# GpSimd's residuals of the attention weights in two pieces of 256 columns

## What was changed

GpSimd's instruction for the residual of an even step becomes two, of columns 0 to 255 and 256 to 511, each with a semaphore of its own. TensorE waits for the first ahead of query block 0 and for the second ahead of query block 2. The residuals of VectorE, and the waits for them, stay as they were.

```diff
+        plo_first = sem("plo_first")
...
-                pe.wait_ge(plo_dve if low_by_dve(g) else plo_pool, lows_before(g))
+                if low_by_dve(g):
+                    pe.wait_ge(plo_dve, lows_before(g))
                 bank = o_ps[n % RING]
                 for q in range(QT):
                     c = slice(q * P, q * P + P)
+                    if not low_by_dve(g) and q % 2 == 0:
+                        pe.wait_ge(plo_pool if q else plo_first, lows_before(g))
                     nc.tensor.matmul(bank[:, q * VW:q * VW + 2 * D + 1], p_hi[:, r, c], v_sb[:, mt, u, 0:2 * D + 1],
...
                     pool.wait_ge(p_ready, g // 2 + 1)
-                    nc.gpsimd.tensor_tensor(p_lo[:, r, :], p_f[:, r, :], p_hi[:, r, :], ALU.subtract).then_inc(plo_pool, 1)
+                    for c, done in ((slice(0, HALF // 2), plo_first), (slice(HALF // 2, HALF), plo_pool)):
+                        nc.gpsimd.tensor_tensor(p_lo[:, r, c], p_f[:, r, c], p_hi[:, r, c], ALU.subtract).then_inc(done, 1)
```

## The computation

```python
def reference(x, w_qkv, w_proj, b_proj):          # x: (8, 384, 32, 32) float32
    h = groupnorm(x, groups=32, eps=1e-5)          # no affine part
    tokens = h.reshape(B, C, N).transpose(0, 2, 1) # N = 1024 tokens, C = 384
    q, k, v = split(tokens @ w_qkv.T)              # 8 heads of 48
    attn = softmax(einsum('bhnd,bhmd->bhnm', q, k) * 48 ** -0.5)
    out = einsum('bhnm,bhmd->bhnd', attn, v)
    out = merge_heads(out) @ w_proj.T + b_proj
    return x + out.transpose(0, 2, 1).reshape(B, C, H, W)
```

## The kernel as it stood

| what | before |
|---|---|
| time, median of 3 runs | 183.7 us (183.68 to 183.73) |
| time of the profiled execution | 183.24 us |
| its span, slowest core | 181.5 us (cores 179.7 to 181.5) |
| TensorE matmul, busy | 163.6 us (90%) |
| VectorE, busy | 144.9 us (80%) |
| ScalarE, busy | 130.9 us (72%) |
| GpSimd, busy | 102.6 us (57%) |
| `p_lo` by GpSimd, x64 | 76.6 us, mean 1199 ns |
| `p_lo` by VectorE, x64 | 55.8 us, mean 874 ns |
| granted TensorE clock | 0.998 of full speed |

### One profiled run, no edit

How to read it: one execution, slowest core, us unless ns; L and a number is a source line. 1 busy time by engine, 2 the same in 40 slices (tenths; PEclk the granted TensorE clock), 3 DMA queues, 4 the chain that set the end, 5 groups by cost and what they waited for, 6 DMA issues and landing times. The chain is left out here.

```text
span 181.5 us, 5038 instructions; the slowest of 8 cores (179.7 to 181.5 us)
## 1 busy us (share of the span) xinstructions
PE 163.6 (90%) x1936; PEld 100.5 (55%) x1936; DVE 144.9 (80%) x335; ACT 130.9 (72%) x214; POOL 102.6 (57%) x112
## 2 busy tenths in 40 slices
PE   0029999999999999999999999999999999999992
PEld 0028343465465656565667766665666655666550
DVE  0559887577497979789998989999999999957354
ACT  2028755585688899898798899998999998763210
POOL 7800006962244655548476656778778877989000
PEclk9999999999999999999999999999999999999999
DMA  4995004846540413130304400310220000000036
GB/s 140 220 322 184 0 0 92 195 87 123 142 86 20 98 32 70 22 69 2 90 2 90 88 16 0 77 28 2 56 45 4 0 6 0 4 0 4 2 120 227
DMA packets 12104, 12.55 MB, mean 69 GB/s; under 512 B 5808, under 2 KB 7344, under 8 KB 12080
## 3 DMA queue, kind: packets, MB, share of 16 engines
q1 hardware_dynamic: 12080, 12.23, 28.2%
HBM read 3.93 MB, written 1.57 MB: 30 GB/s over the span
## 5 line engine op out<-in xcount | busy, mean ns | idle before, releaser
L1063 POOL TENSOR_TENSOR p_lo<-p_f 128x512 f16<-128x512 f32 x64 | 76.6, 1199 | 43.9 <-ACT p_f L711 43.2
L711 ACT ACTIVATE p_f<-score_ps 128x1024 f32<-128x1024 f32 x64 | 65.8, 1031 | 6.2 <-PE score_ps L559 4.6
L874 DVE TENSOR_TENSOR p_lo<-p_f 128x512 f16<-128x512 f32 x64 | 55.8, 874 | 1.4 <-ACT p_f L711 1.4
L868 DVE CUSTOM_DVE_ANT_0 pair_max<-sm_ps,excess 128x512 bf16<-128x512 f32 x64 | 43.6, 681 | 2.7 <-issue 2.0
L734 ACT ACTIVATE excess<-sm_ps 128x512 f32<-128x512 f32 x64 | 38.5, 602 | 6.0 <-PE sm_ps L527 5.2
L574 PE MATMUL o_ps<-v_sb,p_f 128*128 128x97 f16 x512 | 40.4, 204 | 0.4
L574 PEld LDWEIGHTS o_ps<-v_sb,p_f 128*128 128x128 bf16 x512 | 36.7, 97 | 5.9 <-POOL p_lo L1063 1.7
L576 PE MATMUL o_ps<-v_sb,p_lo 128*128 128x49 f16 x512 | 39.5, 184 | 0.0
L576 PEld LDWEIGHTS o_ps<-v_sb,p_lo 128*128 128x128 f16 x512 | 36.3, 96 | 0.7
L549 PE MATMUL score_ps<-q_head,k_head 50*128 50x512 f16 x128 | 25.0, 377 | 0.7 <-DMA q_head<-max_col 0.7
L554 PE MATMUL score_ps<-q_head,k_head 48*128 48x512 f16 x128 | 25.0, 376 | 0.0
(11 more groups left out here) (137 smaller groups left out, 274.5 us busy)
## 6 DMA issues: line engine op xcount, KB each, us to landing
q_head<-qk SPq DMA_DIRECT2D x12, 192.0 KB, 3.8
k_head<-qk SPq DMA_DIRECT2D x12, 192.0 KB, 3.4
p_f<-w_qkv_t SPq DMA_DIRECT2D x3, 576.0 KB, 10.0
x_res<-x SPq DMA_DIRECT2D x6, 256.0 KB, 5.8
out<-x_res SPq DMA_DIRECT2D x6, 256.0 KB, 2.1
wp_st<-w_proj_t SPq DMA_DIRECT2D x1, 576.0 KB, 11.5
q_head<-max_col SPq DMA_DIRECT2D x32, 1.0 KB, 2.0
q_head<-qk SPq DMA_DIRECT2D x4, 128.0 KB, 2.5
```

The source lines that it names most:

```text
L711: nc.scalar.activation(p_f[:, r:r + 2, :].rearrange("p r n -> p (r n)"), score_all[:, b * HALF:(b + 2) * HALF], ACT.Exp, scale=SCALE)\
L868: nc.vector.tensor_tensor_reduce(pair_max[:, k % 2, :], sm_ps[1][:], excess[:, k % 2, :], 1.0 / SHIFT_UNIT, LEAST, ALU.add, ALU.max, max_c ...
L874: nc.vector.tensor_tensor(p_lo[:, r, :], p_f[:, r, :], p_hi[:, r, :], ALU.subtract).then_inc(plo_dve, 1)
L1063: nc.gpsimd.tensor_tensor(p_lo[:, r, :], p_f[:, r, :], p_hi[:, r, :], ALU.subtract).then_inc(plo_pool, 1)
```

## On the chip

Change in run time: +0.72%.

The changed kernel is slower: the ratio to the kernel before is 1.0072, with a 95% interval of 1.0047 to 1.0098, which on 183.7 us is 185.0 us (1.3 us more; 184.6 to 185.5). The median of all its 13 executions, 185.91 us, is higher because six of them ran at some 200 us with a lower TensorE clock on some cores, and the ratio leaves such executions out. The profiled execution took 184.3 us, and the mean span of its 8 cores is 181.9 us, against 180.7 us before.

The account below looks back on a forecast made before the run. The prediction took TensorE and VectorE as both nearly full, and GpSimd as not the bound. It added 0.3 us for TensorE's waits and 0.3 us for VectorE to 183.7 us, giving 184.3 us, range 183.2 to 185.8 us.

Parts of the forecast that it names:

- VectorE, not GpSimd: From 135 to 150 us: VectorE busy 14.73 of 15 us, GpSimd 11.83, so GpSimd is not the bound.
- a GpSimd piece of 256 columns: GpSimd's even-step residual: a piece about 0.65 us, both 1.30 us; first 0.39 us sooner, last 0.26 us later.
- the 16 us forecast: GpSimd over the whole kernel: busy some 16 us longer with two pieces, mostly in idle time.
- TensorE would lose up to 0.5 us: TensorE's waits for GpSimd's last piece: 5 waits end about 0.1 us later, 0.5 us at most, 0.3 us counted.
- The rival: TensorE's 5 waits for GpSimd shrink by most of 1.7 us, to 182.5 us; chance of over 0.2% faster 0.17.
- as the columns moved are the same: VectorE's residuals already overlapping GpSimd's: the split costs them nothing; those just behind lose up to 0.2 us a pair.
- VectorE's term: VectorE's residuals in the 30 us without idle time: some 18 pairs, a tenth of 0.2 us each, 0.3 us added.

## Review

### Why the time rose, and what the prediction had right and wrong

The main cause of the rise from 183.7 to 185.0 us (ratio 1.0072, 1.0047 to 1.0098) is a second instruction of GpSimd that reads SBUF in place of one. The residuals of both engines have two inputs in SBUF; where they meet, each waits for the other, so that the engines take turns, and the second instruction makes a turn of GpSimd 0.15 us longer. With two pieces GpSimd was done 1.04 us behind VectorE's last residual for 0.89 us with one, and VectorE's next residual took 1.06 us for 0.91. From 129 to 149 us, where VectorE has no idle time, the account closes for these four kernels (VectorE's four residuals of one half of a head, and the length of the half):

| GpSimd's work per tile | VectorE's residuals, us | their sum | half, us |
|---|---|---|---|
| one instruction (before) | 0.83 + 0.92 + 0.91 + 1.06 | 3.72 | 6.65 |
| two pieces (after) | 0.77 + 1.06 + 1.06 + 1.06 | 3.95 (+0.23) | 6.88 (+0.23) |
| one, and a small one that reads | 0.98 + 0.92 + 1.09 + 1.09 | 4.08 (+0.36) | 7.02 (+0.37) |
| one, and a small one that only writes | 0.97 + 0.92 + 0.91 + 1.06 | 3.86 (+0.14) | 6.79 (+0.14) |

The last two kernels leave GpSimd's residual whole and put behind it a subtraction of 16 columns (ratio to before 1.0087) or a memset of 128 columns (1.0030). From 129 to 149 us every tenth that VectorE's residuals grew is a tenth of the half. The fourth was 1.06 us before as well, as GpSimd's residual already ended 1.04 us behind VectorE's last one. The small instruction that only writes took its usual 0.20 us while VectorE's residual ran; its cost came from the reading instruction behind it, which it delayed, so the cause is the reading and not merely GpSimd's longer work.

The account is not shown outside that stretch. From 108 to 129 us the halves grew by 0.62 us in all, but in the one from 115 us the residuals went from 3.62 to 3.56 us while the half grew by 0.10. And where VectorE formed only half of each residual, two pieces still made the halves from 129 to 149 us longer, 6.52 us for 6.37, with residuals of 2.80 and 2.85 us in sum; the time then rose by 0.3 us in place of 1.3, within intervals of 0.6 us to either side.

Two pieces with TensorE waiting once, as before, gave the whole loss (1.0073); the added wait of TensorE without the pieces gave none (0.9987, 0.9967 to 1.0006).

Point by point:

- That VectorE, not GpSimd, was the engine to look at, and that the change would cost rather than gain: right. The forecast of 184.3 us, 183.2 to 185.8, held the time, at half of the rise that came, and that is in part luck: of the 0.6 us forecast, 0.3 us was for TensorE, which lost nothing, and VectorE's 0.3 us stood against 1.67 us in the halves from 108 us on, less an unforeseen gain of 0.39 us ahead of them.
- That a GpSimd piece of 256 columns takes about 0.65 us and the two 1.30 us: nearly so. A piece took 0.61 us, and the two 1.19 us where nothing held them, so that the last came 0.15 us later than a whole one of 1.04 us and not 0.26 us; where a pair met VectorE's residual it took 1.63 us (from 131.66 us), for 1.41 us of the whole one. GpSimd was busy 14.8 us longer, for the 16 us forecast.
- That TensorE would lose up to 0.5 us, counted as 0.3, by waiting for a later last piece: wrong, no loss of its own was found. When it waited once, for the last piece, ahead of the whole step, the time was the same as with two waits (1.0073 and 1.0072), and from 129 to 149 us VectorE's residuals account for the whole loss. The rival, that TensorE's waits for GpSimd shrink and give 182.5 us, missed too: the recorded ones fell from 1.7 to 0.4 us and that gained nothing, as the idle time ahead of the value matmuls stayed (5.9 and 5.7 us).
- That where VectorE's residual already overlapped GpSimd's the split would cost nothing, "as the columns moved are the same": this is the step that failed. The wait doesn't go by the columns that are moved together: VectorE's residual ended 0.55 us behind the end of GpSimd's, however much of it lay ahead. So the 0.15 us that a second instruction adds to GpSimd's turn came on top, and it was just two residuals that already met GpSimd's which grew, from 0.92 and 0.91 us to 1.06 us. VectorE's term was set at 0.3 us (18 pairs at a tenth of 0.2 us, which is 0.36, and the tenth had no row behind it). The three halves from 129 to 149 us alone lost 0.68 us, the three ahead of them 0.62 and the three behind 0.37.
- What was not foreseen is a gain, 0.39 us in the half that starts at 84.8 us. VectorE's difference of the keys, also with two SBUF inputs, took 1.28 us when it came 0.04 us behind the start of a whole GpSimd residual, and 0.83 us with the residual in pieces, as VectorE got in between them (-0.45 us; the four residuals of that half grew by 0.08). The residual that closes a half gained in the same way in the halves from 92 us: started 0.47 us into GpSimd's, it took 1.12 us with one piece and 0.69 us with two.

The two halves from 92 to 108 us didn't change at all, though GpSimd worked longer there as well. The traces show why no loss was to be expected: the second residual of each half grew from 0.92 to 1.06 us but the last shrank from 1.12 to 0.69, so that the four went from 3.44 and 3.41 us to 3.30 and 3.12; VectorE was busy less from 93 to 108 us than before (13.07 us for 13.63 on the slowest cores) and had idle time, and TensorE's matmuls were busy all 15.00 us in both kernels. That TensorE sets the pace there fits these numbers; no run isolated it.

### What to carry to other kernels

Where VectorE and GpSimd both run instructions with two SBUF inputs, count GpSimd's work in turns: an instruction of VectorE that meets one waits for its end, so cutting GpSimd's instruction in two lengthens each turn, by 0.15 us here, and VectorE pays it if it has no idle time. Read VectorE's durations, not only its busy share: the same instruction at 0.68, 0.91 and 1.06 us says that it waits inside. Here cutting GpSimd's work gained only where VectorE came while the first piece was running (0.39 us in one half of a head). Ahead of such a cut, check whether the engine that waits would win anything: TensorE's recorded waits for GpSimd shrank by 1.3 us here, and the time rose.

### What the runs showed of the hardware

- Two instructions with two SBUF inputs each, one of VectorE and one of GpSimd, exclude each other. VectorE's of 512 columns ended 0.55 us behind the recorded end of GpSimd's, though alone it takes 0.68 us. So either the wait ends some 0.13 us ahead of the recorded end, or the first 0.13 us of VectorE's instruction pass during the wait; the rows don't tell which.
- A GpSimd subtraction of 16 columns took 0.22 us alone and 0.67 us while VectorE's residual ran. A GpSimd memset of 128 columns took 0.20 us in both cases. The Trainium skill (SBUF — State Buffer, "Who interferes with whom") says that a GpSimd instruction which only writes doesn't contend with a VectorE instruction with two SBUF inputs, and the memset's rows agree.
- VectorE's block maximum, which reads one operand from PSUM, took 0.65 to 0.69 us whether GpSimd was reading or not.
- A wait of TensorE in the middle of its matmuls that is already met cost nothing: with 64 of them added the halves from 129 to 149 us stayed at 6.65 us.
